# Last layer's cross attention: the mask added by VectorE out of PSUM instead of by a product on TensorE

## The edit

With a mask, TensorE makes the scores alone. VectorE adds the mask to them on the way from PSUM to the unit's buffer in SBUF (one more 128 x 308 operation for each unit), signals `masked`, waits for its own signal, and takes the maximum from SBUF. The subtraction and the head-by-head exponential read SBUF too. A PSUM bank is free for the next scores once `masked` has been signalled. The first layer, without a mask, is as it was.

```diff
--- before.py
+++ after.py
@@ -743,7 +743,7 @@
 
     R = 7
     EVERY = 3
-    S = k.signals("kT_ps kT kblock kblock_pool v_ps v mover zeros placed_ps placed padded qT_ps qT mask scores max less exp sums inv norm pT_ps pT wv_ps outT y "
+    S = k.signals("kT_ps kT kblock kblock_pool v_ps v mover zeros placed_ps placed padded qT_ps qT mask masked scores max less exp sums inv norm pT_ps pT wv_ps outT y "
                   "yT step" + LN_SIGNALS + END_SIGNALS)
 
     bank = lambda n: k.psum[:, n, :]
@@ -792,6 +792,11 @@
             mrow = k.tmp("mask_rows", [P, HG, CTX], BF16)
         end = LaneEnd(k, S, st, io, y=y_bank, xT=y_bank)
 
+        def score(u):
+            if mask is not None:
+                return prob[:, u % R, :, :]
+            return bank(u % 4)[:, 0:SC].rearrange("p (h n) -> p h n", n=CTX)
+
         def placing(b):
 
             return bank(6 + b % 2)[:, 0:GROUPS * len(L) * WIDE].rearrange("p (g j n) -> p g j n", g=GROUPS, j=len(L))
@@ -812,9 +817,6 @@
                 pe.wait_ge(S["kT"], 1)
                 pe.wait_ge(S["v"], 1)
                 pe.wait_ge(S["qT"], len(L))
-                if mask is not None:
-                    pe.wait_ge(S["mask"], 1)
-
                 def scores(u):
                     j, hg, t = unit(u)
                     if u % PER == 0:
@@ -826,16 +828,15 @@
                     if u >= 4:
 
                         before = u - 4
-                        if by_head(before):
+                        if mask is not None:
+                            pe.wait_ge(S["masked"], before + 1)
+                        elif by_head(before):
                             pe.wait_ge(S["exp"], before + 1)
                         else:
                             pe.wait_ge(S["less"], others(before))
                     ins = pe.matmul(bank(u % 4)[:, 0:SC], qT[j][:, t * P:(t + 1) * P],
                                     kblock[j][:, HG * hg:HG * hg + HG, :].rearrange("p h n -> p (h n)"),
-                                    start=True, stop=mask is None)
-                    if mask is not None:
-                        ins = pe.matmul(bank(u % 4)[:, 0:SC], k.one16[:, :], mrow[0:1, :, :].rearrange("p h n -> p (h n)"),
-                                        start=False, stop=True)
+                                    start=True, stop=True)
                     ins.then_inc(S["scores"], 1)
 
                 def turn(u):
@@ -917,7 +918,7 @@
                         if by_head(u):
                             act.wait_ge(S["max"], u + 1)
                             for h in range(HG):
-                                ins = act.activation(prob[:, u % R, h, :], bank(u % 4)[:, h * CTX:(h + 1) * CTX], ACT.Exp,
+                                ins = act.activation(prob[:, u % R, h, :], score(u)[:, h, :], ACT.Exp,
                                                      bias=nmax[:, u % R, h:h + 1], accum_out=sums[:, u % R, h:h + 1])
                             ins.then_inc(S["exp"], 1)
                         else:
@@ -978,8 +979,15 @@
                         if u >= R:
 
                             dve.wait_ge(S["exp"], u - R + 1)
-                        dve.tensor_reduce(nmax[:, u % R, :], bank(u % 4)[:, 0:SC].rearrange("p (h n) -> p h n", n=CTX),
-                                          AX.X, ALU.max, negate=True).then_inc(S["max"], 1)
+                        if mask is not None:
+                            if u >= R:
+                                dve.wait_ge(S["pT_ps"], u - R + 1)
+                            elif u == 0:
+                                dve.wait_ge(S["mask"], 1)
+                            dve.tensor_tensor(prob[:, u % R, :, :], bank(u % 4)[:, 0:SC].rearrange("p (h n) -> p h n", n=CTX),
+                                              mrow[:, :, :], ALU.add).then_inc(S["masked"], 1)
+                            dve.wait_ge(S["masked"], u + 1)
+                        dve.tensor_reduce(nmax[:, u % R, :], score(u), AX.X, ALU.max, negate=True).then_inc(S["max"], 1)
                     u = s + 2
                     if 0 <= u < U:
 
@@ -994,7 +1002,7 @@
                         if u >= R:
 
                             dve.wait_ge(S["pT_ps"], u - R + 1)
-                        dve.tensor_tensor(prob[:, u % R, :, :], bank(u % 4)[:, 0:SC].rearrange("p (h n) -> p h n", n=CTX),
+                        dve.tensor_tensor(prob[:, u % R, :, :], score(u),
                                           rep(nmax[:, u % R, :], 2, CTX), ALU.add).then_inc(S["less"], 1)
                     for step, at in enumerate(STEPS_AT):
                         if ended(s, at) is not None:
```

## The computation

```python
def _L3_xattn_ref(x, context, context_mask, Wq, Wk, Wv, Wo):
    ...
    q = (x @ Wq).reshape(B, N, HEADS, hd).transpose(0, 2, 1, 3)
    k = (context @ Wk).reshape(B, M, HEADS, hd).transpose(0, 2, 1, 3)
    v = (context @ Wv).reshape(B, M, HEADS, hd).transpose(0, 2, 1, 3)
    scores = jnp.einsum('bhid,bhjd->bhij', q, k) * scale
    max_neg = -jnp.finfo(scores.dtype).max
    scores = jnp.where(context_mask[:, None, None, :], scores, max_neg)
    attn = jax.nn.softmax(scores, axis=-1)
    out = jnp.einsum('bhij,bhjd->bhid', attn, v)
    out = out.transpose(0, 2, 1, 3).reshape(B, N, DIM)
    return out @ Wo
```

## Baseline

| what | value |
|---|---|
| time, median of 3 runs | 943.86 us |
| time of the profiled execution | 943.83 us |
| its span (slowest core, core 7) | 942.0 us |
| spans of the other cores | 934.9 to 940.7 us |
| PE / PEld busy | 709.1 us / 486.7 us |
| DVE / ACT / POOL busy | 561.3 / 350.5 / 317.8 us |
| mean granted TensorE clock | 0.833 |
| PE busy, 885 to 915 us | nearly without a gap |
| mask product, L837 | x8, 3.5 us busy |
| idle of DVE before L981 for L837 | 13.5 us in 8 waits |

### Its profile

One profiled execution on the slowest core, in us unless ns is written; L12 is line 12 of the kernel. 1 busy time (PEld: TensorE's weight loads), 2 busy tenths in 40 slices (PEclk: granted clock), 3 DMA queues, 4 the chain that ended last, 5 costly groups with the idle time before them and its releaser, 6 DMA issues. The chain is left out here.

```text
span 942.0 us, 11713 instructions; the slowest of 8 cores (934.9 to 942.0 us)
## 1 busy us (share of the span) xinstructions
PE 709.1 (75%) x3780; PEld 486.7 (52%) x3780; DVE 561.3 (60%) x1673; ACT 350.5 (37%) x942; POOL 317.8 (34%) x359
## 2 busy tenths in 40 slices
PE   3579999969685967999759945174798598489782
PEld 2345444358573854555539925152577466347441
DVE  1867667445579887688273159837544656482334
ACT  2237666534242225777202331031543122226232
POOL 1554434320136614445155028714100335300120
PEclk9679999979877987999769965586899599599675
DMA  8200000000000006100000050002300020100000
GB/s 208 86 1 2 1 0 1 1 0 1 1 1 0 1 1 189 47 1 1 1 0 1 1 178 1 0 1 90 43 1 2 11 65 28 28 1 2 1 1 6
DMA packets 12608, 23.67 MB, mean 25 GB/s; under 512 B 2452, under 2 KB 10548, under 8 KB 11524
## 3 DMA queue, kind: packets, MB, share of 16 engines
q1 hardware_dynamic: 11812, 21.40, 8.2%
q0 software_dynamic: 736, 1.53, 0.5%
HBM read 20.23 MB, written 2.68 MB: 24 GB/s over the span
## 5 line engine op out<-in xcount | busy, mean ns | idle before, releaser
L294 POOL TENSOR_TENSOR stats<-stats,minus_half 128x4 f32<-128x4 f32 (+2 forms) x45 | 43.5, 982 | 280.8 <-DVE stats L268 204.8
L1018 POOL TENSOR_TENSOR in_L2w<-in_L2w,inv 128x308 f32<-128x308 f32 x72 | 50.3, 699 | 83.0 <-DVE inv L990 80.6
L981 DVE TENSOR_REDUCE nmax<-psum 128x4 f32<-128x308 f32 x72 | 34.1, 473 | 42.7 <-PE psum L833 29.0
L833 PE MATMUL psum<-kblock,qT 128*128 128x308 f32 x144 | 55.1, 469 | 4.0 <-ACT in_L2w L920 1.6
L1693 POOL TENSOR_TENSOR prob<-prob,inv 128x385 f32<-128x385 f32 (+1 forms) x48 | 41.8, 872 | 45.2 <-DVE inv L1673 45.1
L873 PE MATMUL psum<-in_L2w,placed_values 128*32 128x512 f32 (+3 forms) x120 | 52.7, 560 | 0.6 <-ACT in_L2w L936 0.6
L936 ACT ACTIVATE in_L2w<-psum 128x384 f32<-128x384 f32 x72 | 35.7, 500 | 39.7 <-PE psum L846 39.5
L1566 PE MATMUL psum<-QK,XT 128*128 128x385 f32 (+1 forms) x96 | 42.4, 532 | 1.8 <-POOL prob L1687 1.3
L1108 PE MATMUL psum<-h_parts,signs 128*128 128x512 f32 x160 | 39.9, 403 | 0.7 <-ACT XT L434 0.7
L1590 PE MATMUL psum<-pT,in_L2w 128*128 128x512 f32 (+1 forms) x80 | 40.4, 593 | 0.0
L846 PEld LDWEIGHTS psum<-in_const,in_L2w 128*128 128x128 f32 x216 | 26.7, 145 | 22.5 <-issue 10.1
(11 more groups left out here) (575 smaller groups left out, 1946.7 us busy)
## 6 DMA issues: line engine op xcount, KB each, us to landing
in_L2w<-in_L2w_dram SPq DMA_DIRECT2D x2, 2048.0 KB, 12.8
in_L1wi<-in_L1wi_dram SPq DMA_DIRECT2D x1, 2048.0 KB, 9.7
in_L1wo<-in_L1wo_dram SPq DMA_DIRECT2D x1, 2048.0 KB, 16.0
in_L1wi<-b_rows SPq DMA_DIRECT2D x1, 2048.0 KB, 9.7
in_L<-in_L_dram SPq DMA_DIRECT2D x1, 1988.0 KB, 11.9
in_L<-in_L_dram SPq DMA_DIRECT2D x1, 1280.0 KB, 19.7
in_L<-in_L_dram SPq DMA_DIRECT2D x1, 1028.0 KB, 13.9
X<-in_x_dram SPq DMA_DIRECT2D x4, 256.0 KB, 4.8
```

What stands on the lines that cost most here:

```text
L294: pool.tensor_tensor(st[j][0:n_rows, 0:tiles, 9], st[j][0:n_rows, 0:tiles, 8], k.half[0:n_rows, 0:tiles], ALU.pow).then_inc(S["ln_rs"], 1)
L833: ins = pe.matmul(bank(u % 4)[:, 0:SC], qT[j][:, t * P:(t + 1) * P], kblock[j][:, HG * hg:HG * hg + HG, :].rearrange("p h n -> p (h n)"), ...
L981: dve.tensor_reduce(nmax[:, u % R, :], bank(u % 4)[:, 0:SC].rearrange("p (h n) -> p h n", n=CTX), AX.X, ALU.max, negate=True).then_inc(S[" ...
L1018: pool.tensor_tensor(prob[:, u % R, :, :], prob[:, u % R, :, :], rep(inv[:, u % R, :], 2, CTX), ALU.mult).then_inc(S["norm"], 1)
```

## Forecast, written ahead of the run

The prediction took TensorE to set the pace of the changed stretch: eight mask products removed, 3.0 us at the half clock, worth 1.5 us at the end. So 943.9 - 1.5, less a little, gave 942.3 us, range 940.6 to 944.6 us.

## On the chip

The kernel now needs 0.71% less time.

| | before | after |
|---|---|---|
| time, median of 5 runs | 944.24 us | 937.30 us |
| ratio of the two, 95% interval | | 0.9929, 0.9914 to 0.9943 |
| profiled execution: time / span | 943.83 / 942.0 us | 937.99 / 936.2 us |
| mask-rows operation to the sum behind the attention (`end_y`, VectorE), mean of 8 cores | 34.60 us (33.33 to 35.41) | 28.75 us (25.43 to 29.40) |
| from there to the end of the span, mean of 8 cores | 25.3 us | 25.3 us |

The change is faster by 0.7%, some 7 us. Some executions are slower on one die or on both, whatever the kernel: one of the five before was (958.53 us; the ratio leaves it out), and on the chip of the last two experiments every run of the kernel before was (964.85 to 996.88 us).

What follows compares the result with a forecast made beforehand.

Steps and rivals of the forecast that it cites:

- TensorE sets the pace, VectorE has room, the eight additions cost nothing: Changed stretch: TensorE busy without a gap; VectorE, busy 1.70 of 3.00 us, has room for some 3.8 us of additions.
- TensorE should not wait, or hardly: Changed stretch: TensorE would hardly wait for VectorE's additions, with 1.5 us of slack against about 0.5 us.
- The wait that the forecast named as the tightest: Fourth unit's turn: scaled by GpSimd by 904.18 us, taken up by TensorE at about 905.7 us, 1.5 us of slack.
- A mask product costs 0.37 us, eight cost 3.0 us: TensorE's mask products: 0.37 us each from start to next weight load, 3.0 us removed, all at the half clock.
- The clock rises at about the same moment, so only half of it arrives at the end: TensorE's clock still rises within 906 to 909 us, so 3.0 us at the half clock becomes 1.5 us.
- Had the clock risen earlier, 3.0 us and 940.9 us: Other case for TensorE's clock: it rises earlier with the work, the full 3.0 us arrives, giving 940.9 us.
- Gaps while TensorE waits for VectorE would hold the clock back, 947 us: Strongest opposing case: roughly 6 us behind 909 us take 12, giving 947 us; no separate chance given.

Runs made afterwards that it cites:

- the last two experiments: Kernel after with TensorE drained behind each scores product, 969.68 us; kernel before with the one-row mask product cut to 16 columns, 969.60 us; kernel before beside them 975.79 us.

## Afterwards

### Why the prediction was wrong

The direction was right, the size was not: 942.3 us forecast with 940.6 to 944.6, 937.3 us measured, a gain of 6.9 us where 1.6 was forecast. Main cause of the measured outcome: TensorE sets the pace of the stretch and lost a product that cost it 0.64 us each time, 5.1 us for the eight, and its clock rose earlier with the work, so that all of these 5.1 us and a little more arrived. With the product left out and VectorE as before, the kernel took 937.29 us, against 943.42 us for the kernel before beside it; with the product put back beside VectorE's addition, 942.87 us. Within the noise the product alone carries the difference.

Times of the stretch below are counted from VectorE's mask-rows operation, with which it begins, to the sum behind the attention.

- "TensorE sets the pace, VectorE has room, the eight additions cost nothing": right for the time of the kernel. On the slowest core TensorE has no wait for them, and the kernel without them was no faster. "TensorE should not wait, or hardly" missed on four of the eight cores. The wait that the forecast named as the tightest, the fourth unit's transposes with 1.5 us of slack, came there with 0.9 us (on one of them 1.6 us in three waits), and where the clock rose at 16 us the stretch took 29.0 us with the additions and 28.3 us without. The slack had been read from a stretch at the half clock with the mask products still in it. The slowest core is not one of the four.
- "A mask product costs 0.37 us, eight cost 3.0 us": mis-sized, the first step that failed. That is the distance from its start to the next weight load, and it holds the product and a short hole behind it (0.1 us). The hole ahead of it, 0.3 us, was not counted: the weights over one row are not loaded while the scores product over 128 rows streams. From first to last scores the distance fell by 18.17 - 13.71 = 4.46 us for seven products, 0.64 us each, 5.1 us for eight. The row that showed it was in the trace of before: the mask's weight load had 0.82 us of idle ahead of it, where a load that is made in time has 0.17 us. With the product over 128 rows the loads overlap again and it takes 0.26 us.
- "The clock rises at about the same moment, so only half of it arrives at the end": the step that failed most. By core it rose 22 to 26 us behind the mask-rows operation before, and 16 to 19 us after (on one core at 6). At a fixed moment 5.1 us at the half clock would have given 2.6 us; the stretch became 5.85 us shorter in the mean of the cores (34.60 to 28.75), so about 3.3 us, over half, come from the earlier rise. That is a difference, not measured apart. Counted the other way: a rise that had only moved ahead with the work would have given nearly the whole 5.1 us. Of the 0.75 us beyond, the one core at 6 us makes 0.5.
- "Had the clock risen earlier, 3.0 us and 940.9 us": this named what happened, with the product's price too low; with 5.1 us in its place it gives 938.8 us. On most cores the rise moved by more than the work did: it came 3.4 us behind the start of the last unit's scores before, and 1.2 us after (means, the one core left out).
- "Gaps while TensorE waits for VectorE would hold the clock back, 947 us": on the four cores where TensorE did wait, it did so at the full clock, which stayed. And holes would hardly have done it: with TensorE drained behind each scores product the units had 0.42 us of hole each, and the clock still rose at 19 us.

What bears on the rise was looked for by taking the product apart: no product, 16 to 19 us; a product over 128 rows, 19 us; holes without a product, 19 us; a one-row product of 16 columns, 19 to 21 us; of 308 columns, 22 to 26 us; two such in float32, 38 to 43 us. So holes of this width don't delay it, and the columns over one row do. They are not the whole cause: in the float32 run the half clock lasted another 8 to 12.6 us behind the last one-row product, through transposes and weighings that each of the other runs has too. Why is open. Before, the engine was at work all through 895 to 905 us and still had the half clock (core 7; from:to, length, busy PE, PEld, DVE, ACT, POOL, clock):

```profile
895.00:905.00 10.00, 10.00 (x30) 5.63 (x30) 3.16 (x10) 3.18 (x13) 2.34 (x4) 0.50 0.00 0
```

The Trainium skill ("TensorE: Matmul & The Clock Gate", "What's actually happening") says that the clock is set by how busy the PE has been recently. Taken as the profile's busy time, that doesn't order these runs: 10.00 of 10.00 us busy kept the half clock, while the kernel with TensorE drained behind each scores product, with its holes, got the full one sooner. The measurement decides.

What also stays open is the exact moment on a single core. It varies with an unchanged kernel (22 to 26 us), and one core after had it at 6 us; the starts of the stretch also vary by several microseconds between cores. That is the part of the 6.9 us that isn't accounted for singly.

### What to carry to other kernels

Price a small product on TensorE by the distance between its neighbours with and without it, not by its own duration: a weight load over one row between loads over 128 wasn't made ahead here, and left a hole of 0.3 us ahead of the product and one of 0.1 us behind it. Where such a product must stay, try to fill its rows: over 128 rows it was 0.26 us instead of 0.64, and the time of the whole kernel fell by 5.2 us. That run adds the mask 128 times; zeros in the other 127 rows of the ones would add it once, which was not tried. And in a stretch that starts at the half clock, don't take the moment of the rise as fixed: removing 5.1 us of product shortened this one by 5.9 us, where a fixed moment gives 2.6. A slack that was read at the half clock shrinks with it.

### What the runs showed of the hardware

- TensorE's weight loads are made ahead while a product runs from 128 rows to 128 rows (0.17 to 0.18 us of idle of the loader, products 0.51 us apart), and from 128 to 77 rows (0.18 us); not between 128 rows and one (0.82 us of idle, a hole of 0.26 to 0.30 us). Between two one-row products in float32 no hole is seen (four instructions of 0.51 us and two holes make the 2.65 us of a unit). The Trainium skill ("TensorE: Matmul & The Clock Gate", "Step-by-step: what each phase is for") says that loads are pulled ahead of matmuls in flight where the row groups don't conflict or the load goes to the background weight buffer. The 128-row loads, made ahead of products in the same rows, agree with the second; the one-row load behind a 128-row product was not made ahead (0.82 us of idle). A like idle stands in `weigh`, where a part has only 52 rows (after, core 0, at the full clock):

```profile
901.92 0.13 PEld L874 LDWEIGHTS psum<-in_L2w,placed_values 52*32 52x32 f32 x2 [0.41 <-issue]
902.47 0.64 PEld L847 LDWEIGHTS psum<-in_const,in_L2w 128*128 128x128 f32 x6 [0.41 <-issue]
...
903.27 0.57 PEld L874 LDWEIGHTS psum<-in_L2w,placed_values 128*32 128x32 f32 x4 [0.17 <-issue]
```

  0.41 us into and out of the 52 rows, 0.17 us between full ones. Whether filling them would pay was not tried.

- One-row products kept TensorE at 1.2 GHz longer although the profile shows it as busy: 308 columns in bfloat16 in each unit, against 16, moved the rise from 19 to 21 us to 22 to 26 us. In float32 it came at 38 to 43 us, the last 8 to 12.6 us of them without a one-row product.

- Holes of 0.42 us in each unit of 1.45 us at the half clock didn't delay the rise (19 us, at the start of the last unit's scores).
